# Deformable convolution and attention: the spreading of the offsets in fp16 high and low parts

**Profiler page.** One profiled execution on the slowest core, in us unless ns is written; L12 is line 12 of the kernel. 1 busy time (PEld: TensorE's weight loads), 2 busy tenths in 40 slices (PEclk: granted clock), 3 DMA queues, 4 the chain that ended last, 5 costly groups with the idle time before them and its releaser, 6 DMA issues. The chain is left out here.

```text
span 4363.6 us, 86088 instructions
## 1 busy us (share of the span) xinstructions
PE 3875.4 (89%) x35313; PEld 3225.9 (74%) x35313; DVE 2960.7 (68%) x5872; ACT 2331.1 (53%) x4865; POOL 12.2 (0%) x21
## 2 busy tenths in 40 slices
PE   2699987999879998899988999889988999889988
PEld 1287866877668786787857877687776878769986
DVE  5577756777567775677757776577756777566656
ACT  0355545555555554555546554555545555455545
POOL 0000000000000000000000000000000000000000
PEclk8799988999889998899979999899989999899999
DMA  3343213332043320433205332053312422122211
GB/s 123 114 134 99 88 39 107 119 100 85 26 132 113 96 82 15 149 106 104 78 1 171 100 98 69 10 177 99 94 59 65 147 92 92 42 92 81 81 45 40
DMA packets 318651, 388.65 MB, mean 89 GB/s; under 512 B 20398, under 2 KB 251310, under 8 KB 317966
## 3 DMA queue, kind: packets, MB, share of 16 engines
q1 hardware_dynamic: 318250, 383.07, 27.8%
HBM read 314.11 MB, written 68.88 MB: 88 GB/s over the span
## 5 line engine op out<-in xcount | busy, mean ns | idle before, releaser
L1335 PE MATMUL bank<-work,wt 128*128 128x256 f16 x13824 | 1723.8, 272 | 40.4 <-DVE x L763 40.3
L1335 PEld LDWEIGHTS bank<-work,wt 128*128 128x128 f16 x13824 | 1325.5, 97 | 177.5 <-issue 37.9
L756 DVE TENSOR_TENSOR work<-bank,work 128x360 f16<-128x360 f32 (+1 forms) x1536 | 847.5, 552 | 366.6 <-ACT work L1060 358.3
L1060 ACT ACTIVATE work<-bank 128x360 f16<-128x360 f32 (+1 forms) x1536 | 747.7, 487 | 551.8 <-PE bank L1358 527.9
L1358 PE MATMUL bank<-work 128*128 128x180 f16 (+1 forms) x9216 | 1006.4, 247 | 11.8 <-issue 9.8
L1358 PEld LDWEIGHTS bank<-work 128*128 128x128 f16 x9216 | 785.7, 98 | 85.8 <-issue 57.8
L1046 ACT ACTIVATE work<-work 128x512 f16<-128x512 f32 (+1 forms) x640 | 375.9, 587 | 456.3 <-DVE work L733 456.3
L733 DVE SCALAR_TENSOR_TENSOR work<-work,bank 128x512 f32<-128x512 f32 (+1 forms) x640 | 402.3, 629 | 261.9 <-ACT work L1039 245.8
L1039 ACT ACTIVATE work<-bank,small 128x512 f32<-128x512 f32 (+1 forms) x640 | 409.4, 640 | 300.0 <-PE bank L1312 239.1
L741 DVE SCALAR_TENSOR_TENSOR work<-work 128x512 f16<-128x512 f32 (+1 forms) x640 | 406.8, 636 | 79.8 <-ACT work L1046 76.5
L1468 PE MATMUL bank<-wqkvt,work 128*128 128x384 f32 x1024 | 359.6, 508 | 3.0 <-ACT c L1139 3.0
(11 more groups left out here) (160 smaller groups left out, 3392.2 us busy)
## 6 DMA issues: line engine op xcount, KB each, us to landing
work<-xt_scratch SPq DMA_DIRECT2D x1536, 128.0 KB
work<-in_x_dram SPq DMA_DIRECT2D x64, 512.0 KB, 3.9
xt_scratch<-work SPq DMA_DIRECT2D x128, 256.0 KB, 3.6
x<-in_x_dram SPq DMA_DIRECT2D x64, 512.0 KB, 4.9
out_dram<-x SPq DMA_DIRECT2D x64, 512.0 KB, 3.1
work<-in_x_dram SPq DMA_DIRECT2D x48, 640.0 KB, 4.2
work<-in_x_dram SPq DMA_DIRECT2D x16, 576.0 KB, 5.2
x<-in_L_conv_w_conv_dram SPq DMA_DIRECT2D x1, 2304.0 KB, 11.1
```

The lines of the kernel that those rows point to most:

```text
L756: nc.vector.tensor_tensor(lo, src, hi, ALU.subtract).then_inc(s("s_lo"), 1)
L1060: nc.scalar.activation(hi, src, ACT.Copy).then_inc(s("s_hi"), 1)
L1335: ins = mm(bank[BANK_O][:, oh * MP:(oh + 1) * MP].rearrange("p (u n) -> p u n", u=MB), wt[:, k * NH + half, a, oh * P:(oh + 1) * P], S[par ...
```

**Timings so far.**

- median of 3 runs: 4368.71 us (4357.76 to 4376.6)
- profiled execution, its time / its span: 4365.41 us / 4363.6 us
- mean granted TensorE clock: 0.942
- busy: TensorE matmul: 3875.4 us (89%)
- busy: TensorE weight load: 3225.9 us (74%)
- busy: VectorE: 2960.7 us (68%)
- busy: ScalarE: 2331.1 us (53%)
- main convolution (L1335), 13824 matmuls of 128x256 fp16: 1723.8 us
- sampling (L1358), 9216 matmuls: 1006.4 us

**Task.**

```python
# x: (8, 256, 64, 64) fp32
x = x + deform_conv(group_norm(x))      # layer 0
x = x + linear_attention(group_norm(x)) # layer 1
...
# layer 0: a 3x3 convolution gives 27 maps: 9 dy, 9 dx, 9 mask
out = conv_general_dilated(x, w_off, padding=1) + b_off
o1, o2, m = split(out, 3, axis=1)
py, px = ys + o1, xs + o2
sampled = bilinear(x, py, px)           # 9 taps, zero outside
y = sampled * sigmoid(m)
return einsum("bkhw,ok->bohw", y, w_conv)
```

**Patch.** The offsets of a chunk are no longer kept as one fp32 array: ScalarE writes them, scaled, as fp16 (`off_hl[0]`), and VectorE writes what is left over (the scaled PSUM value less the high part) as fp16 too (`off_hl[1]`), in the chunk's step 8. The spreading is two fp16 matmuls per table half, summed in PSUM, instead of one fp32 matmul. It moves from step 8 to step 9, and what follows it moves by one step too. The fp32 form stays in the branch for far offsets, whose array is laid elsewhere.

```diff
-LAST_STEP = 13
+LAST_STEP = 14
...
+    spread16 = sb("spread16", [P, 2, P], f16)
...
-    offs = carve(5376, HW, f32)
+    off_hl = [carve(5376 + CH // 2 * n, CH, f16) for n in range(2)]
+
+    offs = carve(17408, HW, f32)
...
+        d.inc(nc.vector.tensor_copy(spread16[:, :, :], spread[:, :, :]))
...
-            if k == 9:
+            if k == 10:
                 rd.at((n * NC + c) * R_STEPS)
                 dve.wait_ge(s("r_ready"), n * NC + c + 1)
...
+                if k == 8 and isinstance(n, int):
+                    dve.wait_ge(s("off_copied"), n * NC + c + 1)
+                    nc.vector.scalar_tensor_tensor(off_hl[1], bank[BANK_F1][:, :], wall[:, 1, 3:4], off_hl[0], ALU.mult,
+                                                   ALU.subtract).then_inc(s("off_low"), 1)
-                if k >= 9:
+                if k >= 10:
                     offset_step(n, c, k)
...
-                    nc.scalar.activation(offs[:, c * CH:(c + 1) * CH], bank[BANK_F1][:, :], ACT.Copy,
-                                         scale=wall[:, 1, 3:4]).then_inc(s("off_copied"), 1)
-                if k == 9:
+                    nc.scalar.activation(off_hl[0] if isinstance(n, int) else offs[:, c * CH:(c + 1) * CH],
+                                         bank[BANK_F1][:, :], ACT.Copy, scale=wall[:, 1, 3:4]).then_inc(s("off_copied"), 1)
+                if k == 10:
...
             pe.wait_ge(s("off_copied"), n * NC + c + 1)
             pe.wait_ge(s("xt_copied1"), n * NC + c + 1)
+            if isinstance(n, int):
+                pe.wait_ge(s("off_low"), n * NC + c + 1)
             for e, b in enumerate((BANK_F0, BANK_F1)):
-                ins = mm(bank[b][:, :], spread[:, e, :], offs[:, c * CH:(c + 1) * CH], start=True, stop=True)
+                if isinstance(n, int):
+                    for part in range(2):
+                        ins = mm(bank[b][:, :], spread16[:, e, :], off_hl[part], start=part == 0, stop=part == 1)
+                else:
+                    ins = mm(bank[b][:, :], spread[:, e, :], offs[:, c * CH:(c + 1) * CH], start=True, stop=True)
...
-                if k == 8:
+                if k == 9:
                     spread_out(n, c)
```

More of the change, by code:

```diff
@@ L669, in offset_step @@
                 nc.vector.tensor_scalar(r_d[64:105, :], r_d[64:105, :], -8.0, SX, ALU.max, ALU.mult).then_inc(s("r_read"), 1)
-            if k == 10:
+            if k == 11:
                 rd.at((n * NC + c) * R_STEPS + 1)
@@ L676, in offset_step @@
                 rd.inc(nc.vector.tensor_copy(dxw[64:64 + KK, cols], r_d[64:64 + KK, :]))
-            if k == 11:
+            if k == 12:
                 rd.at((n * NC + c) * R_STEPS + 3)
@@ L684, in offset_step @@
                                                       ALU.mult))
-            if k == 12:
+            if k == 13:
                 rd.at((n * NC + c) * R_STEPS + 5)
@@ L688, in offset_step @@
                 rd.inc(nc.vector.tensor_copy(vhat[0:63, cols], r_hat[0:63, :]))
-            if k == 13:
+            if k == 14:
                 rd.at((n * NC + c) * R_STEPS + 6)
```

**Predicted.** The prediction took TensorE, working back to back in the spreading between sampling steps, as the limit. It summed 4368.7 - 51 (those chunks) - 2 (ahead of image 0) + 5 (short VectorE waits) = 4321 us, range 4300 to 4350.

**After the run.** Change in run time: -1.2%.

| | before | after |
|---|---|---|
| median of 6 runs | 4361.87 us (4356.46 to 4376.6) | 4315.28 us (4306.53 to 4320.15) |
| ratio, 95% interval | | 0.9884 [0.987, 0.9898] |
| span of the profiled execution | 4363.6 us | 4312.4 us |
| mean granted TensorE clock | 0.942 | 0.942 |
| busy: TensorE matmul | 3875.4 us | 3822.6 us |

The account below looks back on a forecast made before the run.

Parts of the forecast that it names:

- 49 us, by the clock 51, from the 56 chunks between sampling steps: Spreading between sampling steps: fp16 matmuls save TensorE 0.87 us a chunk, 49 us over 56, about 51 at granted clock 0.93.
- VectorE's low part of the offsets isn't waited for there: Between sampling steps: VectorE's added operation, about 0.68 us, is ready at 849.4; TensorE wants it at about 850.0.
- Later steps shift by one with no new wait: Steps of a chunk after the spreading: each moves one step later and causes no new wait, so no cost.
- 5 us taken off for short waits on VectorE: Whole kernel: some 5 us of the gain lost because short waits on VectorE grow when TensorE hurries.
- 2 us less ahead of image 0: Chain of 8 chunks ahead of image 0: about 1 us less TensorE, 0.7 us more VectorE a chunk, 2 us less.
- The clock as a danger: TensorE's granted clock: a fall by a hundredth would take back about 40 us, ending near no change (within 0.5%: chance 0.09).
- 4385 us if TensorE waits for the low part: Strongest way to slower: TensorE waits some 1.2 us a chunk, 67 us over 56 chunks; chance of slower 0.03.

**Why the prediction was right, and where a step missed.**

The forecast was 4321 us, the measured time 4315.28, faster by 46.6 us, ratio 0.9884 [0.987, 0.9898]. The main cause is the one named: the four fp16 matmuls of a chunk hold TensorE 0.87 us where the two fp32 ones held it 1.72, and in the chunk looked at between the sampling steps TensorE works without a gap on either side of them. With the matmuls alone changed, at the old steps and with no low part made, the kernel took 4305.48 us (0.9872), and the interval between neighbouring chunks fell by 0.85 to 0.87 us each time. With the fp32 matmuls put back into the changed kernel it took 4352.46 us (0.9971), and the seven sampling stages that hold a front took 49.7 us more than with the fp16 ones.

- **49 us, by the clock 51, from the 56 chunks between sampling steps.** Right for the matmuls: the seven sampling stages with a front fell by 48.5 us with them alone. The 2 us added for a lower clock had nothing under them: the windows they were read from show the spreading busy for 1.88 us a chunk at a mean clock of 1.00 (7.53 us for 4 chunks) and at 0.93 (9.41 us for 5). The Trainium skill, "FP8 and Floating Point Precision", section TensorE Precision Notes, says that true fp32 takes four passes through the array; the traces agree, with 0.86 us for one fp32 matmul of 512 columns and 0.22 for one in fp16.
- **VectorE's low part of the offsets isn't waited for there.** Right. In a chunk that was looked at it was ready 0.58 us ahead of TensorE, and TensorE waited for it in none of the 56 chunks. Taking the operation away left the stages within 1.5 us (2914.6 and 2913.1). It took 0.74 us where 0.68 was forecast. The reading that VectorE stands idle under the fp32 matmuls (848.42 to 850.14 in the trace of before) was too wide: its idle time of 1.63 us began at 849.68 only, and it worked for most of the time until then.
- **"Later steps shift by one with no new wait."** This step failed. With the later steps alone (fp32 matmuls, no low part of the offsets) the seven stages took 12.6 us more than before; with fp16 matmuls and no low part, the later steps took 10.3 us more than the old ones (2913.1 against 2902.8). The transposes of a chunk wait for VectorE's low part of x in 7 of 8 chunks where they waited in 3. Over the seven stages these waits were 18.6 us before and 38.3 with the later steps alone, but other waits got shorter: TensorE's idle time rose by 6.7 us in all, and its busy time by 5.9, at the same mean clock of 0.96. So the new waits are only part of the cost. When VectorE's last parts were put back one step, these waits went from 56 back to 29, but that kernel took 4386.88 us and TensorE came later in it. That the later steps cost 10 to 13 us is shown; which of the moved parts does it stays open.
- **5 us taken off for short waits on VectorE.** The sign is right, the reason isn't. The fp16 matmuls alone, at the old steps, made no new waits (TensorE idle for 237.9 us of the seven stages against 237.6 before): the loss in the stages is 10 to 13 us, and it comes from the later steps.
- **2 us less ahead of image 0.** Mis-sized: it was 14.2. The sum had the matmuls and the new operation but not the move, which is the largest term there. With the later steps alone sampling began 23.1 us earlier, with them beside the fp16 matmuls 12.1 (206.1 to 194.0). The parts of the 14.2 are about 6 from the matmuls, 12 from the move and 4 lost to the new operation. The next chunk's first low part of x now runs under the matmuls, and a reduction and a cast stand behind its second one, so TensorE waits 2.17 us for it in most chunks instead of 4.07. And behind the shorter wait the 36 matmuls of the offset convolution took 2.13 us in 5 of 7 chunks (3.4 and 3.7 us in the others), where before they took 3.4 to 4.0 us in all seven. After the change they took 3.0 to 4.0 us again, and so the move gave less there.
- **The clock as a danger.** It kept its mean, 0.942, over the kernel, but not in every stretch. In image 0's front it was 0.79 before, 0.90 with the later steps alone, and 0.76 after the change. The shorter matmuls cost time there: with the fp32 ones in the changed kernel sampling began 5.5 us earlier, at a clock of 0.92, and the 36 matmuls of the offset convolution took 2.13 us in each of the seven later chunks. By the Trainium skill, "TensorE: Matmul & The Clock Gate", section What's actually happening, the low clock is the default and activity lifts it; the rows here agree, as less work of TensorE between the same waits (1.66 and 2.17 us in most chunks of either kernel) goes with a lower clock.
- **4385 us if TensorE waits for the low part.** That case didn't come: no chunk between the sampling steps waited. Its sum is slightly off, as 4321 and 67 make 4388.

So the total was as near as it is by luck, because two misses cancel: the front of image 0 won 12 us more than forecast, and the stages won 35.3 us instead of 51, of which 5 were allowed for. The forecast gain was 47.7 us and the measured one 46.6. Parts that weren't changed differ by more than that between traces (the seven attention layers took 745.1 us before and 729.5 with the fp32 matmuls put back), so the last few us of the sum are not explained. Beside the matmuls the later steps and the low part won 8.5 us in the front and lost 13.2 in the stages, and in the whole neither won nor lost a difference that the intervals can tell: 0.9872 [0.9851, 0.9894] for the matmuls alone, 0.9884 [0.987, 0.9898] for the whole.

**What to carry to other kernels.**

An operation of the limiting engine that gets shorter is worth its full difference where that engine works back to back; read that from the timeline on either side of it. When a change also moves other work by a step, cost the move by itself, in each place where the plan runs: here it won 23 us in a serial front with the long matmuls, 12 with the short ones, and lost 10 to 13 us in the overlapped stages. An experiment that changes data can switch a data-dependent branch: put zeros where a part is left out rather than the other part once more.

**What the runs showed of the hardware.**

- TensorE's clock after short waits. Behind a wait of 1.06 us ten matmuls of 128x256 took 1.25 us at a clock of 1.00, behind one of 1.93 us they took 2.29 us at 0.50. In the front of image 0, with the later steps alone, a wait of 2.17 us was followed by a clock of 1.00 in some chunks and by slower matmuls in others; before, waits of 4.07 us were followed by 0.50 to 0.61. So the length of the wait alone doesn't decide it, and a wait that grows by 0.9 us can cost 1 us more behind it.
- Shorter matmuls can make a serial stretch longer. With fp16 matmuls in place of fp32 ones at the same steps, image 0's front took 5.5 us more (197.7 against 192.2), at a clock of 0.76 against 0.92; TensorE was idle for about the same time in both (37.5 and 37.3 us from 94 us on) and busy for 66.2 us against 60.9.
- In three intervals between neighbouring chunks of one overlapped stage the parts add up to 0.02 us: the fp16 matmuls are 0.85 to 0.87 us in each, with or without the move, and the low part 0.00 to 0.01 us.
